# One of four value tiles of the first attention is multiplied after the second pair of scores

**Trace summary.** The page is one execution under the profiler, slowest core; times in us unless marked ns, Lnnn a source line. Parts: engine busy times, 40 slices in busy tenths (PEclk is TensorE's granted clock), DMA queues, the critical chain, the costliest instruction groups (busy, mean ns, idle before and its releaser), DMA issues. The chain is left out here.

```text
span 453.7 us, 7946 instructions; the slowest of 8 cores (450.3 to 454.3 us)
## 1 busy us (share of the span) xinstructions
PE 418.5 (92%) x2660; PEld 313.9 (69%) x2660; DVE 293.3 (65%) x771; ACT 303.9 (67%) x710; POOL 205.8 (45%) x193
## 2 busy tenths in 40 slices
PE   2999999889789999999999899999989799889996
PEld 1667666657568878878788788778675465655695
DVE  0465666468886685866858120557738889999433
ACT  2577787533668998898997662177535999995212
POOL 4112120036577877877787210013430799996000
PEclk9999999999999999999999999999999999999999
DMA  6800000013081020211100000050010297000000
GB/s 197 251 21 1 2 1 2 1 46 95 1 255 44 28 72 24 64 45 56 48 0 4 1 0 0 1 201 1 1 48 0 92 296 264 0 3 0 1 1 12
DMA packets 15916, 24.76 MB, mean 55 GB/s; under 512 B 4431, under 2 KB 8419, under 8 KB 15620
## 3 DMA queue, kind: packets, MB, share of 16 engines
q1 hardware_dynamic: 15876, 24.26, 17.3%
HBM read 24.11 MB, written 0.14 MB: 53 GB/s over the span
## 5 line engine op out<-in xcount | busy, mean ns | idle before, releaser
L973 DVE CUSTOM_DVE_ANT_0 psum<-psum,b_future 128x128 f32<-128x128 f32 (+1 forms) x64 | 31.9, 499 | 47.8 <-PE psum L748 46.6
L946 DVE SCALAR_TENSOR_TENSOR b_part<-psum,b_bqk,b_rope 64x512 f32<-64x512 f32 x64 | 48.0, 750 | 2.3
L1016 POOL TENSOR_TENSOR b_qk_l<-b_qk,b_qk_h 128x512 fp32r<-128x512 f32 x30 | 38.3, 1290 | 19.5 <-ACT b_qk_h L873 18.9
L890 ACT ACTIVATE b_pr<-psum,b_nmax 128x128 f32<-128x128 f32 (+1 forms) x64 | 34.0, 532 | 18.3 <-DVE b_nmax L973 18.3
L1643 ACT ACTIVATE c_decays<-c_reach,c_nega 128x512 f32<-128x512 f32 x64 | 43.7, 715 | 1.5 <-DVE c_hs L1783 0.2
L1008 POOL TENSOR_TENSOR b_qk<-b_part 128x512 f32<-128x512 f32 x32 | 41.1, 1293 | 7.6 <-DVE b_part L946 7.5
L1485 PEld LDWEIGHTS psum<-ident,c_scaled 128*128 128x128 f32 x256 | 27.4, 141 | 20.9 <-POOL c_scaled L1877 14.0
L574 DVE TENSOR_REDUCE a_nmax<-psum 128x2 f32<-128x256 f32 (+3 forms) x32 | 26.3, 823 | 22.3 <-PE psum L374 21.8
L1485 PE MATMUL psum<-ident,c_scaled 128*128 128x128 f32 x256 | 35.0, 279 | 4.9 <-POOL c_scaled L1877 2.5
L508 ACT ACTIVATE a_pr<-psum,a_nmax 128x128 f32<-128x128 f32 (+3 forms) x64 | 33.3, 527 | 4.2 <-DVE a_nmax L574 3.4
L895 ACT ACTIVATE b_pr<-b_pr,b_rsum 128x128 f32<-128x128 f32 (+1 forms) x64 | 36.0, 563 | 0.0
(11 more groups left out here) (274 smaller groups left out, 1133.9 us busy)
## 6 DMA issues: line engine op xcount, KB each, us to landing
b_wqk<-in_b_wqk SPq DMA_DIRECT2D x16, 256.0 KB, 2.9
d_up<-in_d_wup SPq DMA_DIRECT2D x8, 512.0 KB, 12.7
b_wv<-in_b_wv SPq DMA_DIRECT2D x8, 256.0 KB, 2.7
b_wo<-in_b_wo SPq DMA_DIRECT2D x1, 2048.0 KB, 11.7
d_dn<-in_d_wdn SPq DMA_DIRECT2D x8, 256.0 KB, 12.9
a_wqkv<-in_a_wqkv SPq DMA_DIRECT2D x4, 384.0 KB, 5.6
b_rope<-in_b_rope SPq DMA_DIRECT2D x1, 1024.0 KB, 7.3
m_up<-in_m_wup SPq DMA_DIRECT2D x4, 256.0 KB, 3.0
```

The lines of the kernel that those rows point to most:

```text
L890: act.activation(pr[s % (LAG + 1)][:, 0:w], sc[s % 2][:, 0:w], ACT.Exp, bias=nmax[:, s:s + 1], scale=-1.0, accum_out=ssum[:, s:s + 1]).the ...
L946: ins = v.scalar_tensor_tensor(out=t[lo:lo + half_p, 1, :], in0=xb_of(h, c)[hi:hi + half_p, :], scalar=bqk[lo:lo + half_p, c, 1, h:h + 1], ...
L973: v.tensor_tensor_reduce(out=x, in0=x, in1=future[:, S - w:S], scale=1.0, scalar=-LEAST, op0=ALU.add, op1=ALU.min, accum_out=nmax[:, s:s + ...
L1016: pool.tensor_tensor(qk_l[h % 2][c][:, :], qk[c][:, :], qk_h[h % 2][c][:, :].bitcast(F32), ALU.subtract).then_inc(sem("b_qk_lo"), 1)
```

**Starting point.**

- median of 3 runs: 456.59 us (455.16 to 473.21)
- the profiled execution: 456.89 us
- span of the profiled core (1): 454.3 us, granted TensorE clock 0.987
- spans of the eight cores: 450.3 to 454.3 us, granted clock 0.987 to 0.998
- TensorE busy: 418.5 us (92%)
- ScalarE, VectorE busy: 303.9 us (67%), 293.3 us (65%)

**Task.**

```python
qkv = jnp.einsum('bsh,oh->bso', hidden_states, w_qkv)
qkv = qkv.reshape(B, S, 3, num_heads, head_dim)
qkv = jnp.transpose(qkv, (2, 0, 3, 1, 4))
q, k, v = (qkv[0], qkv[1], qkv[2])
scores = jnp.einsum('bhqd,bhkd->bhqk', q, k) * scale
scores = jnp.where(causal, scores, jnp.finfo(scores.dtype).min)
probs = jax.nn.softmax(scores, axis=-1)
attn = jnp.einsum('bhqk,bhkd->bhqd', probs, v)
return jnp.einsum('bsh,oh->bso', attn, w_o)
```

**Patch.** The four token tiles are no longer taken in order as two halves. Three of them, in the order 2, 3, 1, are multiplied and copied where all four were; tile 0 is multiplied after `scores(1)`, behind a wait for the copies of the first three (it shares the bank `ob` with tile 1), and copied by ScalarE after the exponentials of pair 1. Tiles 2 and 3 lie in `tp[1]`, tiles 0 and 1 in `ob`.

```diff
+            VALUES = [(2, 3, 1), (0,)]
+
+            def value_bank(j):
+                return (ob, tp[1])[j // HT], j % HT
@@ TensorE
                     def values(n):
 
-                        dst = (ob, tp[1])[n]
-                        for t in range(HT):
-                            j = n * HT + t
+                        if n:
+                            pe.wait_ge(sem("a_xb_out"), values_turn(0) + 1)
+                        for j in VALUES[n]:
+                            dst, t = value_bank(j)
                             for kt in range(KD):
...
                     values(0)
-                    values(1)
                     pe.wait_ge(sem("a_const"), 48)
                     for u in range(PAIRS_A + 3):
                         g, at = u // A_GPAIRS, u % A_GPAIRS
                         if u < PAIRS_A:
                             scores(u)
+                        if u == 1:
+                            values(1)
                         if 2 <= u < PAIRS_A + 2:
                             turn(u - 2)
@@ ScalarE
                     def take_values(n):
                         act.wait_ge(sem("a_xb_in"), values_turn(n) + 1)
                         act.wait_ge(sem("a_zeroed"), 3)
-                        for t in range(HT):
-                            ins = act.activation(val[:, n * HT + t, :, 0:A_HD],
-                                                 (ob, tp[1])[n][:, t * D:(t + 1) * D].rearrange("p (h d) -> p h d", d=A_HD),
+                        for j in VALUES[n]:
+                            src, t = value_bank(j)
+                            ins = act.activation(val[:, j, :, 0:A_HD],
+                                                 src[:, t * D:(t + 1) * D].rearrange("p (h d) -> p h d", d=A_HD),
                                                  ACT.Copy)
                         ins.then_inc(sem("a_xb_out"), 1)
...
                     take_values(0)
-                    take_values(1)
                     for u in range(PAIRS_A + 2):
...
                                act.activation(pr[s % 6][:, 0:w], sc_of(u, n)[:, 0:w], ACT.Exp, bias=nmax[:, s:s + 1],
                                                scale=1.0, accum_out=ssum[:, s:s + 1]).then_inc(sem("a_exp"), 1)
+                        if u == 1:
+                            take_values(1)
```

**Forecast.** Bound taken: the chain through all engines at the first attention's start. Gain 0.9 - 0.15 = 0.75, about 0.8 us: 456.6 - 0.8 = 455.8 us, shaded for the clock to 455.6 us; range 453.6 to 457.1 us.

**After the run.** The edit hardly moved the run time (-0.49%).

The changed kernel took 454.76 us against 456.78 us (medians of 12 executions each). The ratio is 0.9951, 95% interval 0.9932 to 0.9971: about 2.2 us less (1.3 to 3.1). The profiled execution took 455.41 us, its slowest core 452.7 us.

The account below looks back on a forecast made before the run.

Parts of the forecast that it names:

- head start: First attention: with one of four value tiles taken out ahead of them, first scores come 0.9 us earlier.
- The first scores waited for the value product, so a tile less gains 0.9 us there.: Start of first attention: queries ready at 15.33 us, first score pair at 16.42 us; one tile less gains 0.9 us.
- The tile waits for ScalarE's copies and delays the third pair by some 0.15 us, which leaves 0.75 us.: Between second and third score pair: three copies take 1.0 us, third pair starts at about 17.7 instead of 18.44 us.
- It reaches the end.: Everything behind follows the first attention's chain, so about 0.8 us reaches the end: 456.6 to 455.8 us.
- The clock may add something, shaded in as 0.2 us.: Filling TensorE's gap may spare some cores the half clock at 20 to 22 us, worth up to 1 us.
- The strongest way to be slower: a half-clock stretch more.: Tile's wait and late copy eat 0.8 us; slowest core gets one more 3 us half-clock stretch: 458.1 us.

**Why the prediction was right on direction and range, and one term too small.**

The main cause of the measured gain of 2.2 us is that the moved tile fills a 0.78 us gap of TensorE, and so keeps cores from a stretch of half clock right behind it; the 0.7 us by which the program became shorter is the smaller part. Over all traces that stretch came on 18 of 32 cores where the gap was idle and on none of 32 where it was filled. Two runs show what it is worth. With only the gap filled by an unread product and nothing moved, the kernel took 0.9971 of the time before (0.9945 to 0.9997), 1.3 us less (0.1 to 2.5, so that it is the larger part is likely and not certain). With the head start kept and the gap left idle it took 1.002 (0.9995 to 1.0045), no gain. Both together, the change itself, took 0.9951 (0.9932 to 0.9971). The two parts do not add up from the kernel before (a gain of 1.3 and a loss of 0.9 us): idle time in that place let 3 of 8 cores fall to half clock before the change, and 10 of 16 when the head start was kept without the filling. Once the gap is filled, the head start does pay: from 0.9971 to 0.9951 is 0.9 us, an estimate from two ratios with wide intervals, but near the 0.7 us of the traces.

The slowest core decides. A core with three half-clock stretches, as its low mean clock shows, was met in 9 of 21 executions of the kernel before (457.5 to 459.6 us; the others took 453.4 to 457.4 us), in all 11 with the head start and the idle gap, and in none of 11 each with the gap filled, by the change or by the unread product.

- *The first scores waited for the value product, so a tile less gains 0.9 us there.* Right: 0.85 us, on every core.
- *The tile waits for ScalarE's copies and delays the third pair by some 0.15 us, which leaves 0.75 us.* Right: the third pair started 4.84 us behind the value product (4.82 us by the forecast), the three copies took 0.94 us (1.0), the fourth took 0.39 us (0.33) and fell in ScalarE's idle time.
- *It reaches the end.* Right for a core that meets no stretch: the interval from its first value product to the transposition of the layer's output went from 84.23 to 83.52 us, 0.71 us, and the rest took 353.3 us before and 353.4 us after. But the time is that of the slowest of eight cores, and what sets apart the slowest is the number of half-clock stretches it meets, at 1.1 to 1.6 us each, and how late it begins (the value product started between 12.8 and 14.7 us).
- *The clock may add something, shaded in as 0.2 us.* This is the step that failed, by its size. The cause was named (the idle time ahead of the third pair and the half clock from 20 to 22 us), and its price on one core put at up to 1 us; the stretch at this place cost 1.1 us before, and 3 of 8 cores of the traced execution had it. The sum took only a fifth of that price, a guess at how often the slowest core is spared; that share was too small. Taking 0.71 from the 2.2 us leaves 1.5 us for it (0.6 to 2.4), against the 0.2 us of the sum. The forecast gain was 1.0 us in all, against 2.2 us. The 454.76 us measured lie 0.8 us below the forecast of 455.6 us and inside the range of 453.6 to 457.1 us.
- *The strongest way to be slower: a half-clock stretch more.* It did not come with this change, but such stretches, at this place on 10 of 16 cores and some 30 us behind it on 6, are what cancelled the head start when the gap stayed idle.

The rows of the kernel with the gap left idle show the fall: TensorE was idle for 0.77 us, and a little later was granted 0.62 and then 0.53 of full speed, while it was busy for 1.80 and 2.00 of 2 us. The Trainium skill, page "TensorE: Matmul & The Clock Gate", section "A second HAM failure mode: psum-queue depth-cycling", tells of a kernel whose TensorE idles briefly and often between groups of products and swings between the two clock levels for it. The traces agree as far as a short idling goes, here a single gap of 0.77 us with the half clock behind it on 18 of 32 cores. The same page of the Trainium skill, in Part 1, says that the number of slow products at a kernel's start varies from run to run, because the monitor of TensorE's activity is not in step with the kernel. The traces agree in that one execution had cores with and without the stretch, with the same work and the same gap (3 of 8 before, 10 of 16 with the head start alone).

What stays open: why the head start alone raised the share of cores from 3 of 8 to 10 of 16, and why 6 of those 16 cores had a further stretch about 36 us behind the start of the value product, which none of 8 had before and 1 of 8 after the change. Nor is it shown whether the change had a part in a stretch about 19 us behind that start, on 2 of 8 cores before and none of 8 after. With 8 cores such numbers are loose. A further stretch in the second attention, 24 to 40 us behind the transposition of the first layer's output (granted clock 0.79 over 8 us), which 4 of 8 cores had before and 6 of 8 after, is in both kernels and was not studied; it adds to the scatter of the time.

**What to carry to other kernels.**

Where a kernel on eight cores is timed by its slowest, look at the granted clock of every core by short windows before pricing a change: a stretch on a few cores can set the time. A short idle gap of TensorE ahead of dense work is a good place for work that has to be done anyway; in this kernel even a useless product there paid. Moving work out of TensorE's path without closing such a gap may bring nothing, though the trace of any single core without a stretch shows the gain.

**What the runs showed of the hardware that was not expected.**

- A kernel with an additional, unread value product of 1.08 us on TensorE was 0.3% faster (0.9971, 0.9945 to 0.9997).
- A kernel with a quarter of the value product left out was not faster (1.002, 0.9995 to 1.0045).
- The same idle gap, in the same execution, was followed by half clock on some cores and not on others: 18 of 32 over four traces, and none of 32 over four traces with the gap filled.
- The fall to half clock comes late: the idle 0.77 us ended at 19.02 us on core 0 of the kernel with the gap left idle, the row up to 20 us still has 1.00, and the low clock lies in the two rows behind it (0.62 and 0.53), in which TensorE was busy for 1.80 and 2.00 of 2 us.
